# Second expert biases on VectorE, the last expert tile in column halves, and small moves at the start and in the turn to the expert stage

### Which function is being tuned?

```python
h = x @ W.T + b + 2.0 * (x @ A[slot]) @ Bm[slot]       # a LoRA adapter for each row
x = x + attention(h)                                   # 32 query heads, 8 groups, RoPE, causal; @ Wo + bo
h2 = polyval(coeffs[::-1], x)                          # degree 7
ratio = mean(|h2[text]|) / mean(|h2[vision]|)          # for each row
scores = softmax(concat(h2, ratio) @ gate_w + gate_b)  # 3 experts
top_val, top_idx = top_k(scores, 2)                    # the experts of a row are those of its token 0
for i in range(2):
    e = top_idx[:, 0, i]
    f = (tanh, gelu, silu)[e]
    x = x + top_val[i] * (f(h2 @ w1[e] + b1[e]) @ w2[e] + b2[e])
```

### What was edited?

- `add_b2` moves from GpSimd to VectorE. It was two instructions for each tile (a product into `b2_sum`, then a sum into `acc`, each waiting for the one before); it becomes one `scalar_tensor_tensor` for each tile, placed between the other instructions of VectorE's stream in the second half of the expert stage. The order of the tiles is now that of `B2_AT`.
- The last tile's `down` becomes `down_last`: columns 0 to 255 into one PSUM bank, columns 256 to 511 into the other. `add_expert` of that tile and the store of the last row are in the same halves.
- The rounding of the last `up` weight chunk (`split_hi(UPS_READY - 1)`) on ScalarE goes from step 59 to the head of step 60. `up(0)` waits for high parts alone at first, and has its four products with low weight parts last.
- `gate_products` does its four products with the high part of `h2` first and those with the low part behind, each group with its own wait.
- Functions 12 to 15 on ScalarE go ahead of `a_hi(2)` and `terms(7)`.
- At the start: the loads of `bias_rows` and `ident` go from ScalarE's queue to SyncE's, behind `x_late`; on GpSimd's queue the adapters of rows 0 to 3 go ahead of the angle tables; and TensorE has 12 instead of 10 idle matmuls.

```diff
@@ -148,7 +148,7 @@
 
 
 
-B2_ROWS = (0, 1, 2, 3, 6, 7, 4, 5)
+B2_AT = {u: i for i, u in enumerate((0, 2, 1, 3, 4, 6, 5, 7, 8, 9, 10, 11, 12, 13, 14, 15))}
 
 
 
@@ -478,6 +477,11 @@
                 sp.dma_start(x_early[:, k * C:(k + 1) * C], x_T[:, k, 0:C]).then_inc(s_x_early[k], 16)
             sp.dma_start(x_late[:].rearrange("p (k n) -> p k n", k=KT), x_T[:, :, C:2 * C]).then_inc(s_x_late, 16)
 
+            for to, src in ((bias_rows[0:KT, :], bias.rearrange("(k p) -> k p", p=P)),
+                            (bias_rows[KT:KT + NE * KT, :], b1.rearrange("e (k p) -> (e k) p", p=P))):
+                sp.dma_start(to, src).then_inc(s_bias_rows, 16)
+            sp.dma_start(ident[:], c_ident).then_inc(s_ident, 16)
+
             def load(i):
                 if i >= RAW:
                     sp.wait_ge(s_lo, i - RAW + 1)
@@ -519,19 +523,18 @@
             sp.wait_ge(s_S, ITEMS)
             sp.dma_start(b2_bc[:], b2.rearrange("e c -> (e c)").partition_broadcast(P)).then_inc(s_b2, 16)
             for r in range(B):
-                sp.wait_ge(s_b2_sum, B2_ROWS.index(r) + 1)
-                sp.wait_ge(s_moe, TOP * (r + 1))
-                sp.dma_start(out[r], acc[:, r * C:(r + 1) * C]).then_inc(s_out, 16)
-            sp.wait_ge(s_out, 16 * B)
+                sp.wait_ge(s_second, max(B2_AT[TOP * r], B2_AT[TOP * r + 1]) + 1)
+                for half in range(2 if r == B - 1 else 1):
+                    n = C // 2 if r == B - 1 else C
+                    sp.wait_ge(s_moe, TOP * (r + 1) + half)
+                    sp.dma_start(out[r][:, half * n:(half + 1) * n],
+                                 acc[:, r * C + half * n:r * C + (half + 1) * n]).then_inc(s_out, 16)
+            sp.wait_ge(s_out, 16 * (B + 1))
 
         @block.scalar
         def _(act):
             for k in range(KT):
                 act.dma_start(W_sb[:, k * C:(k + 1) * C], W_T[:, k]).then_inc(s_WT[k], 16)
-            for to, src in ((bias_rows[0:KT, :], bias.rearrange("(k p) -> k p", p=P)),
-                            (bias_rows[KT:KT + NE * KT, :], b1.rearrange("e (k p) -> (e k) p", p=P))):
-                act.dma_start(to, src).then_inc(s_bias_rows, 16)
-            act.dma_start(ident[:], c_ident).then_inc(s_ident, 16)
 
             def part(i):
 
@@ -701,6 +704,8 @@
                     if n > 3:
                         act.wait_ge(s_Y, n - 3)
                     act.copy(by_head(oT_hi[:]), by_half(bank(PV_BANK))).then_inc(s_oT_hi, 1)
+                if n == 60:
+                    split_hi(UPS_READY - 1)
                 if n == 64:
                     apply(0)
                     apply(1)
@@ -731,7 +736,7 @@
                     experts[u] = load_chosen(act, u)
                 if n == 59:
                     for i, c in enumerate(CHUNKS):
-                        if c[0] == n:
+                        if c[0] == n and i < UPS_READY - 1:
                             split_hi(i)
                 if live(n):
 
@@ -774,10 +779,10 @@
                 apply(i)
             h2T_evacuate(4)
             h2T_evacuate(5)
+            for i in range(12, 16):
+                apply(i)
             a_hi(2)
             terms(7)
-            for i in range(12, 16):
-                apply(i)
             a_hi(3)
             apply(16)
             apply(17)
@@ -1030,15 +1035,42 @@
 
                 r = u // TOP
                 row = acc[:, r * C:(r + 1) * C]
+                if u == TILES - 1:
+                    for half in range(2):
+                        at = slice(half * C // 2, (half + 1) * C // 2)
+                        dve.wait_ge(s_down, u + 1 + half)
+                        dve.wait_ge(s_second, TILES)
+                        dve.wait_ge(s_moe, u + half)
+                        dve.scalar_tensor_tensor(out=row[:, at], in0=bank(DOWN_BANKS[(u + half) % 2])[:, at],
+                                                 scalar=shares[:, u:u + 1], in1=row[:, at],
+                                                 op0=ALU.mult, op1=ALU.add).then_inc(s_moe, 1)
+                    return
                 dve.wait_ge(s_down, u + 1)
                 if u % (TOP * HB) == 0:
                     dve.wait_ge(s_share, u // (TOP * HB) + 1)
-                if r >= B - 2:
-                    dve.wait_ge(s_b2_sum, B2_ROWS.index(r) + 1)
+                if r >= HB:
+                    dve.wait_ge(s_second, B2_AT[TOP * r + 1] + 1)
                 if u > 0:
                     dve.wait_ge(s_moe, u)
                 dve.scalar_tensor_tensor(out=row, in0=bank(DOWN_BANKS[u % 2]), scalar=shares[:, u:u + 1], in1=row,
                                          op0=ALU.mult, op1=ALU.add).then_inc(s_moe, 1)
+
+
+            def add_b2(u):
+
+                r, done = u // TOP, B2_AT[u]
+                row = acc[:, r * C:(r + 1) * C]
+                if u not in experts:
+                    experts[u] = load_chosen(dve, u)
+                if done == 0:
+                    dve.wait_ge(s_b2, 16)
+                dve.wait_ge(s_share, r // HB + 1)
+                if r < HB:
+                    dve.wait_ge(s_moe, TOP * (r + 1))
+                if done > 0:
+                    dve.wait_ge(s_second, done)
+                dve.scalar_tensor_tensor(out=row, in0=b2_bc[:, bass.ds(experts[u] * C, C)], scalar=shares[:, u:u + 1], in1=row,
+                                         op0=ALU.mult, op1=ALU.add).then_inc(s_second, 1)
 
             def add_item(m):
                 dve.wait_ge(s_Y, m + 1)
@@ -1164,22 +1196,30 @@
                 route_shares(1, i)
             add_expert(6)
             add_expert(7)
-            add_b1(8)
-            add_b1(9)
-            add_b1(10)
-            add_b1(11)
+            for u, second in ((8, (0, 2)), (9, (1, 3)), (10, (4, 6)), (11, (5, 7))):
+                add_b1(u)
+                for v in second:
+                    add_b2(v)
             a_lo(8)
             a_lo(9)
             add_b1(12)
+            add_b2(8)
+            add_b2(9)
             add_expert(8)
             add_b1(13)
+            add_b2(10)
             a_lo(10)
+            add_b2(11)
             add_expert(9)
             a_lo(11)
+            add_b2(12)
             add_b1(14)
+            add_b2(13)
             add_expert(10)
             add_b1(15)
+            add_b2(14)
             a_lo(12)
+            add_b2(15)
             for u in range(11, 14):
                 add_expert(u)
                 a_lo(u + 2)
@@ -1188,9 +1228,9 @@
 
         @block.gpsimd
         def _(pool):
+            load_adapters(pool, (0, 1, 2, 3))
             for i, src in enumerate((c_cos[:, 0:P], c_sin[:, 0:P], c_cos[:, C:C + P], c_sin[:, C:C + P])):
                 pool.dma_start(angles[:, i * P:(i + 1) * P], src).then_inc(s_angles, 16)
-            load_adapters(pool, (0, 1, 2, 3))
             pool.wait_ge(s_lora[0], 16 * B)
             pool.dma_start(lb_rows(0, 1), lb_rows(0, 0)).then_inc(s_lb[0], 16)
             pool.wait_ge(s_lora[1], 16 * B)
@@ -1254,25 +1294,6 @@
                 for j in (i, i + 1):
                     hi, lo = weights(slot_of(kind, which, j % RAW), 0, C)
                     pool.tensor_tensor(lo, raw_of(j), hi.bitcast(F32), ALU.subtract).then_inc(s_lo, 1)
-
-
-            def add_b2(r):
-                done = B2_ROWS.index(r)
-                if done == 0:
-                    pool.wait_ge(s_b2, 16)
-                    pool.wait_ge(s_share, 2)
-                pool.wait_ge(s_poly, B) if r >= B - 2 else pool.wait_ge(s_moe, TOP * (r + 1))
-                row = acc[:, r * C:(r + 1) * C]
-                for u in (TOP * r, TOP * r + 1):
-                    e = load_chosen(pool, u)
-                    link(pool.tensor_tensor(b2_sum[:], b2_bc[:, bass.ds(e * C, C)], shares[:, u:u + 1].to_broadcast([P, C]),
-                                            ALU.mult))
-                    ins = pool.tensor_tensor(row, row, b2_sum[:], ALU.add)
-                    if u % TOP == 0:
-                        link(ins)
-                    else:
-                        ins.then_inc(s_b2_sum, 1)
-                        pool.wait_ge(s_b2_sum, done + 1)
 
             for n in range(FIRST, LAST):
                 if live(n):
@@ -1298,8 +1319,6 @@
                     add_bo((2, 3, 6, 7).index(n))
             for i in range(APART, len(CHUNKS)):
                 split_lo(i)
-            for r in B2_ROWS:
-                add_b2(r)
 
         @block.tensor
         def _(pe):
@@ -1348,7 +1367,7 @@
 
 
             pe.wait_ge(s_idle, 1)
-            for i in range(10):
+            for i in range(12):
                 pe.matmul(bank(7), u_hl[:, 0:P], u_hl[:, 0:C], start=True, stop=True)
             for k in range(KT):
                 x_hi, x_lo = x_half(k, 0)
@@ -1491,14 +1510,17 @@
                 if half == 0:
                     i = NUMBER["G", 0, 0]
                     ring_free(i)
-                    pe.wait_ge(s_free, NUMBER["H", HB - 1, 0] + 1)
                     to = i % RING
                 else:
```

(54 more changed lines are left out.)

### What did one profiled run look like?

One profiled execution on the slowest core, in us unless ns is written; L12 is line 12 of the kernel. 1 busy time (PEld: TensorE's weight loads), 2 busy tenths in 40 slices (PEclk: granted clock), 3 DMA queues, 4 the chain that ended last, 5 costly groups with the idle time before them and its releaser, 6 DMA issues.

```text
span 720.7 us, 12216 instructions
## 1 busy us (share of the span) xinstructions
PE 706.1 (98%) x3663; PEld 594.3 (82%) x3663; DVE 416.0 (58%) x974; ACT 458.5 (64%) x1250; POOL 512.9 (71%) x495
## 2 busy tenths in 40 slices
PE   8999999999999999999999999999999989999996
PEld 6788888888888888888888888888878868777884
DVE  4733655555555545555555576777657665897332
ACT  4756566656666676675556657767676745885651
POOL 4788789668777987796567756877798855620776
PEclk9999999999999999999999999999999999999999
DMA  8715012102221332230101211112234131400001
GB/s 256 177 60 183 0 31 69 49 15 59 75 74 44 90 87 74 61 87 31 30 30 30 75 41 32 45 60 75 74 91 144 59 97 66 131 1 1 31 30 59
DMA packets 52177, 49.07 MB, mean 68 GB/s; under 512 B 4418, under 2 KB 38610, under 8 KB 52114
## 3 DMA queue, kind: packets, MB, share of 16 engines
q1 hardware_dynamic: 50850, 46.39, 21.6%
q10 hardware_dynamic: 752, 1.12, 0.5%
q0 software_dynamic: 512, 0.79, 0.4%
HBM read 45.93 MB, written 2.10 MB: 67 GB/s over the span
## 4 chain that ended last, share of the span: by engine, by line
PE 74%; POOL 9%; DVE 6%; ACT 5%; issue 4%; POOLq 1%; DMA 1%; ACTq 1%; DVEq 0%
PE psum L1311 11%; PE psum L1309 11%; PE psum L1310 11%; PE psum L1451 7%; PE psum L1465 7%; PE psum L1464 7%; PE psum L1469 7%; POOL acc L1270 3%; POOL b_sum L1268 2%; PE psum L1487 2%; PE psum L1437 2%; PE psum L1484 2%; PE psum L1485 2%; ACT probs L744 1%; POOL W_lo L1207 1%
## 5 line engine op out<-in xcount | busy, mean ns | idle before, releaser
L744 ACT ACTIVATE probs<-probs,neg_max 128x64 f32<-128x64 f32 (+1 forms) x256 | 92.9, 364 | 134.0 <-DVE neg_max L1084 134.0
L1207 POOL TENSOR_TENSOR W_lo<-raw,W_hi 128x512 fp32r<-128x512 f32 x132 | 171.2, 1319 | 4.8 <-ACT W_hi L578 4.7
L1285 POOL TENSOR_TENSOR probs<-probs,row_inv 128x128 f32<-128x128 f32 (+1 forms) x128 | 62.3, 508 | 129.9 <-DVE row_inv L903 129.9
L1309 PE MATMUL psum<-hT_hi,W_hi 128*128 128x512 f32 x320 | 130.0, 406 | 0.0
L1311 PE MATMUL psum<-hT_hi,W_lo 128*128 128x512 f32 x320 | 125.3, 391 | 0.0
L1310 PE MATMUL psum<-hT_lo,W_hi 128*128 128x512 f32 x320 | 125.1, 391 | 0.0
L1237 POOL TENSOR_TENSOR rot_s<-rot_s,tables 128x512 f32<-128x512 f32 x80 | 103.4, 1293 | 2.7 <-ACT rot_s L620 2.3
L1464 PE MATMUL psum<-W_hi,oT_hi 128*128 128x512 f32 x256 | 101.0, 394 | 2.6 <-DVE acc L1049 2.5
L1465 PE MATMUL psum<-W_lo,oT_hi 128*128 128x512 f32 x256 | 100.1, 391 | 0.0
L1049 DVE TENSOR_TENSOR acc<-psum,acc 128x512 f32<-128x512 f32 x64 | 43.9, 686 | 81.8 <-PE psum L1469 81.8
L578 ACT CAST W_hi<-raw 128x512 fp32r<-128x512 f32 x132 | 78.8, 637 | 16.6 <-DMA raw<-in_L_attn_Wq 6.8
(11 more groups left out here) (219 smaller groups left out, 1494.1 us busy)
## 6 DMA issues: line engine op xcount, KB each, us to landing
raw<-in_L_attn_Wq SPq DMA_DIRECT2D x48, 256.0 KB, 2.8
raw<-in_L_attn_Wo SPq DMA_DIRECT2D x48, 256.0 KB, 2.8
raw<-in_L_ffn_w SPq DMA_DIRECT2D x20, 256.0 KB, 2.8
raw<-in_L_attn_Wk SPq DMA_DIRECT2D x12, 256.0 KB, 2.7
raw<-in_L_attn_Wv SPq DMA_DIRECT2D x12, 256.0 KB, 2.9
acc<-in_x SPq DMA_DIRECT2D x4, 512.0 KB, 5.2
out<-acc SPq DMA_DIRECT2D x8, 256.0 KB, 2.2
b_bc<-in_L_ffn_b SPq DMA_DIRECT2D x2, 768.0 KB, 5.3
```

What stands on the lines that cost most here:

```text
L744: ins = act.activation(part, part, ACT.Exp, bias=neg_max[:, col:col + 1], accum_out=row_sum[:, col:col + 1])
L1207: pool.tensor_tensor(packed_view(lo, kind), split_view(raw_of(i), kind), packed_view(hi.bitcast(F32), kind), ALU.subtract).then_inc(s_lo, 1)
L1309: pe.matmul(to, s_h, m_h, start=first and i == 0, stop=False)
```

### How fast was the old version?

| | before |
|---|---|
| time, median of 3 runs | 723.17 us (722.77 to 723.37) |
| the profiled execution's own time | 722.59 us |
| its span | 720.7 us |
| PE busy | 706.1 us (98%) |
| DVE, ACT, POOL busy | 416.0, 458.5, 512.9 us |
| chain that ended last: PE, POOL, DVE, ACT, issue | 74%, 9%, 6%, 5%, 4% |
| in it: `add_b2`, POOL L1270 and L1268 | 3% and 2% |
| `out` stores, 256 KB each, issue to landing | 2.2 us |

### What did the forecast say?

TensorE, busy 98%, was taken to bound nearly the whole span, with only the end set by GpSimd's second biases. End 2.7, waits 1.4 and start 0.2 us came off 723.2, giving 718.9 us, range 716.8 to 721.4.

### Did it help?

New time over old: 0.9937, so faster.

The changed kernel takes 719.55 us (median of 6 runs, 715.48 to 720.59) against 723.3 us before (6 runs, 722.77 to 724.03): a ratio of 0.9937, with a 95% interval of 0.992 to 0.9954 (estimated from all the runs; the two medians alone give 0.9948). It is faster, by 3.75 us between the medians. The kernel after spreads over 5 us where the one before spreads over 1.3.

A forecast was written before the change was run, and what follows sets the result against it.

The forecast's parts named there:

- The end: End of the span: second biases on VectorE remove 2.2 us of GpSimd's tail; halves and a smaller store 0.5 more.
- the last tile in halves: Last expert tile: halves shorten the last sum from 0.75 to about 0.4 and shrink the last store, 0.5 us.
- Do second biases on VectorE hold TensorE up?: Expert tiles: no; each costs about 0.75 us, and gaps of about 2 us between VectorE's instructions hold two.
- TensorE's waits: First up product 0.6 us goes, gate products' 0.6 mostly goes, half of 0.7 for a function's result: 1.4 us together.
- The start: First rounded x: TensorE's 0.9 us wait shrinks with ScalarE rid of three issues; idle matmuls fill most: 0.2 us gained.
- the late tables: Start: VectorE stands some 4 us for angle tables, TensorE behind it; with second biases delaying tiles 2 us, about 725 us.
- The clock: Start: without a gap the granted clock may rise earlier and give more, limited by x arriving in pieces; no size given.

The follow-up runs named there:

- the kernel without the collision: The changed kernel with GpSimd's first weight roundings held back until VectorE has rounded the adapters, angle tables still late: 716.53 us, ratio 0.99.

### Why was the prediction right in its sum and wrong in its steps?

The main cause of the gain is the end of the kernel: with the second biases on VectorE alone, the kernel took 719.8 us against 723.49 before, and from the start of the last expert sum to the end of the span it took 3.2 us instead of 6.8. A rounding on ScalarE moved by one step brought nearly as much: alone, 720.46 us. Against both stood a loss at the start: with the moves of the start alone (small loads on SyncE's queue, the adapters ahead of the angle tables, twelve idle matmuls) the kernel took 729.12 us. The forecast of 718.9 us lies 0.65 us from the measured 719.55, and that is luck: gains of 1.4 us at the end and 1.8 us in TensorE's waits were missed, and a loss of 4.2 us at the start was put down as a gain of 0.2.

- **The end.** Forecast: 2.2 us, from GpSimd's last second bias back to the last sum on VectorE, and 0.5 for the last tile in halves with a smaller store; 2.7 in all. It was 4.1. The mechanism was right, and what was missed is the stores. Three of 256 KB left one behind the other at 716.87, since rows 6 and 7 had to wait for row 5. I took the 3.9 us from GpSimd's end to the span's end for one store. Without GpSimd's order only the last row's store is left: with the second biases alone moved it is 2.5 us from the end of the last sum to the end of the span, 1.4 less. The halves were sized well behind the last sum's start, 0.5 us, of which TensorE gave 0.15 back ahead of it.
- **Do second biases on VectorE hold TensorE up?** Forecast: no, since two of 0.75 us fit in gaps of 2 us. They did: VectorE still waits 0.39 us for TensorE behind each pair, and from the first up tile to the last add it is 127.1 us, before 127.0.
- **TensorE's waits.** Forecast: 0.6 us for a low weight part at the first up tile, most of 0.6 for a low part ahead of the gate products, and half of a wait of 0.7 for a function's result, 1.4 in all. The stretch from the first scores to the first up tile alone won 3.2. The two waits of 0.6 went. The one for the function went too (the step from the last tile's low products to the next transposes fell from 1.75 to 0.91 us), but the transposes behind it then waited 0.4 us for VectorE and the next tile 0.2, and nothing was left of it: from `turn(3)` to `turn(6)` it took 13.65 us before and 13.63 after. The step that failed is that the list ended there: TensorE's longest wait, 2.5 us for a sum of VectorE at 582.7, wasn't in it. It belonged to the rounding that the change moves. ScalarE stood 2.6 us for a weight load, ahead of the exponentials; the sum was the last of those that stood behind them. With the rounding alone moved, that wait fell from 2.5 to 0.4 us, and the median from 723.49 to 720.46.
- **The start.** Forecast: 0.2 us gained, and the late tables only as the way in which it might end badly. It lost 4.2 us. GpSimd issued the tables at 9.76 to 11.9 us instead of 1.42 to 3.7, the last landed at 16.9, and VectorE takes them in order. With the tables first again and all else changed, the kernel took 715.19 us, 4.4 less than as changed. I had the danger and its place, but gave it no weight in the sum.
- **The larger part of that loss was not foreseen at all.** One subtraction of VectorE, with both inputs in SBUF, started at 18.66 us and took 3.22 us; the three beside it took 0.68 each. GpSimd began two roundings at 18.78, over at 21.32, and the subtraction ended 0.56 us behind them. With those held back until VectorE was done, the subtraction took 0.68 us again, the first scores came at 58.8 us instead of 61.4, and the kernel took 716.53 us. The Trainium skill, "SBUF — State Buffer", section "SBUF: two separate sides", describes this: an operation of VectorE with two SBUF inputs and one of GpSimd that reads SBUF take a shared pair of ports as a lock, for a whole instruction, and the one that starts first has it. The trace agrees that one waits in full, but by the recorded starts not on which: here the subtraction's record began 0.12 us ahead of GpSimd's, and it waited for two instructions and not for one.
- **The clock.** Forecast: without a gap behind the idle matmuls it might rise earlier. TensorE did reach its full pace earlier: the first products of x follow each other by 0.23 us from 6.55 us on, which they did only from 11.05 us before (0.43 until then), and it came 2.5 us earlier to the transposes of the tables. That the gap was the reason isn't shown. With the second biases alone moved, there were ten idle matmuls and a gap of 1.16 us behind them, and the first four products took 1.20 us all the same, against 1.09 in the changed kernel and 2.08 before. The granted clock is recorded as 1.00 in all three up to 11 us, so the difference shows in the pace alone. It is worth nothing at the first scores. With the tables first, TensorE waits 1.7 us for VectorE's work on the adapters and reaches the scores at 57.2 us, as before. As changed, the wait of 4.8 us brought the granted clock from 1.00 to 0.50 of full speed (24 to 26 us), 1.2 GHz, and the adapters' first products followed each other by 0.43 us again.

What stays open is the spread of the changed kernel, 715.48 to 720.59. Its two shortest runs, 715.48 and 716.78, lie about where the kernel without the collision lies (715.52 to 717.44), and the shortest has a mean granted clock of 1.000 where the two longest have 0.995. That suggests that VectorE and GpSimd miss each other in some executions, but no trace of such an execution shows it.

### What carries over to other kernels?

Before moving a load behind others on its queue, look at what takes it in program order, and add the work queued behind that. When the last engine at the end is relieved, count every store that was waiting for it, not the last alone. In the list of waits, go through the longest first and ask of each whether any part of the change touches the chain behind it, even on another engine.

### What did the runs show of the hardware?

- A subtraction of 128x512 on VectorE with both inputs in SBUF waits for GpSimd's instructions in full: 3.22 us beside two of them, 0.68 us without, in the same kernel. Held back, GpSimd ran into VectorE later instead: VectorE's two subtractions for the adapters' second factor took 2.40 us there, and 1.28 in the changed kernel. It went both ways: the second of GpSimd's two roundings took 1.78 us there, and 1.30 in the changed kernel.
- Instructions of VectorE with one input in PSUM kept their time beside GpSimd: in the changed kernel a sum at 619.12 us took 0.69 and a subtraction at 619.73 took 0.68, in the midst of GpSimd's roundings, while a product with both inputs in SBUF took 1.79 us at 617.30, and 0.68 at its shortest elsewhere.
- Behind a wait of TensorE the granted clock fell to 0.50 in some executions and not in others: after 2.66 us with the second biases alone moved (583 to 585 us) and after 1.85 us with GpSimd's roundings held back (21 to 24 us), but not after 2.50 us at the former place in the kernel before. At 0.50 the products of 512 columns followed each other by 0.43 us instead of 0.23.
- The same start took two courses: with ten idle matmuls and a gap behind them, the first four products took 2.08 us in the kernel before (gap 0.88 us) and 1.20 with the second biases alone moved (gap 1.16 us).
